# Moving the residual add to VectorE, the statistics to step 9 and the second normalisation into step 10

## The diff under test

The residual add leaves GpSimd: VectorE adds each half of x to x1 right behind the multiplication of that half, and waits for its own multiplication in between. Projection results that lie in the bank since the end of the step before are read ahead of the step's third bias addition, no longer behind it. The statistics move from the middle of step 10 to the end of step 9, and ScalarE's normalisation from the end of step 11 to the middle of step 10, ahead of the step's k half and of its last copy of transposed probabilities. Of the next batch's tasks, hT0 goes to the end of step 5, hT1 to the middle of step 8, q to step 9 and k to step 10.

```diff
--- before.py
+++ after.py
@@ -79,13 +79,14 @@
 
 STEPS = H
 AUX_PRO = ["hT0", "hT1", "q", "k"]
-AUX_MID = {0: "q1", 1: "k1", 2: "ytr2", 3: "v0", 5: "v1", 6: "ytr3", 7: "yT1", 9: "hT0", 10: "q", 11: "k",
+AUX_MID = {0: "q1", 1: "k1", 2: "ytr2", 3: "v0", 5: "v1", 6: "ytr3", 7: "yT1", 8: "hT1", 9: "q", 10: "k",
            12: "ytr0", 13: "h2T0", 14: "lg", 15: "pos"}
-AUX_END = {6: "yT0", 7: "pr0", 8: "pr1", 9: "hT1", 13: "h2T1", 14: "ytr1"}
+AUX_END = {5: "hT0", 6: "yT0", 7: "pr0", 8: "pr1", 13: "h2T1", 14: "ytr1"}
 POST = ["ytr2", "ytr3", "yT0", "yT1", "pr0", "pr1", "h2T0", "h2T1", "lg", "pos"]
 AHEAD = ["hT0", "hT1", "q", "k"]
 LONG = ["q", "k", "q1", "k1", "v0", "v1", "pr0", "pr1", "lg", "pos"]
-NORM_STEP = 11
+STATS_STEP = 9
+NORM_STEP = 10
 LAG = 2
 
 PV_PARTS = [[0], [1], [2, 3]]
@@ -351,7 +352,7 @@
                                  ).then_inc(last_gb_in, 16)
 
             def keep_x1(p):
-                sp.wait_ge(x1_done, p + 1)
+                sp.wait_ge(x1_done, 2 * (p + 1))
                 sp.dma_start(out[bass.ds(p * T, T), :].rearrange("(t p) c -> p t c", p=P), x1[:]).then_inc(x1_kept, 16)
 
 
@@ -698,6 +699,13 @@
                         copy_transposed(kind, *turned, 1)
                     if kind != "end":
                         exps(kind, b, i, (1,))
+                    if i == NORM_STEP and kind in ("loop", "last"):
+
+                        act.wait_ge(shift_step, 2 * b)
+                        for tt in range(TT):
+                            ins = nc.scalar.activation(rows[:, tt, 0:C], x1[:, tt, :], ACT.Identity, bias=shift[:, tt:tt + 1],
+                                                       scale=rstd[1][:, tt:tt + 1])
+                        ins.then_inc(normed[1], 1)
                     if part and part[2] == len(PV_PARTS) - 1:
                         copy_sums(kind, b, i, *part[:2])
                     for name in reads_of(kind, i, 0):
@@ -712,13 +720,6 @@
                     for name in reads_of(kind, i, 1):
                         if name not in LONG:
                             task(kind, b, name)
-                    if i == NORM_STEP and kind in ("loop", "last"):
-
-                        act.wait_ge(shift_step, 2 * b)
-                        for tt in range(TT):
-                            ins = nc.scalar.activation(rows[:, tt, 0:C], x1[:, tt, :], ACT.Identity, bias=shift[:, tt:tt + 1],
-                                                       scale=rstd[1][:, tt:tt + 1])
-                        ins.then_inc(normed[1], 1)
 
             each_batch(act, body)
 
@@ -818,8 +819,12 @@
                         dve.wait_ge(last_in, 32)
                     else:
                         dve.wait_ge(xr_in, 96 * (bb + 1))
-                    v.tensor_tensor(x1[:, 2 * i:2 * i + 2, :], aux[:, :].rearrange("p (u c) -> p u c", u=2),
+                    half = slice(2 * i, 2 * i + 2)
+                    v.tensor_tensor(x1[:, half, :], aux[:, :].rearrange("p (u c) -> p u c", u=2),
                                     mod_row[:, 0:1, :].to_broadcast([P, 2, C]), ALU.mult).then_inc(aux_free, 1)
+                    dve.wait_ge(aux_free, turn + 1)
+                    v.tensor_tensor(x1[:, half, :], x1[:, half, :], (xin if kind == "end" else h2)[:, half, :], ALU.add
+                                    ).then_inc(x1_done, 1)
                 elif name == "lg":
                     router_choice(bb, turn)
                 elif name == "pos":
@@ -950,22 +955,22 @@
                         add_bias(kind, b, i, (1,))
                     if i == 2 and kind in ("first", "loop"):
                         ln_stats(0, b + 1, xin, x_in, 16 * (b + 1))
-                    if i == 10 and kind != "first":
-                        if kind == "end":
-
-                            dve.wait_ge(aux_free, turn_of(kind, b, "pr1") + 1)
-                            v.tensor_tensor(x1[:], x1[:], xin[:], ALU.add).then_inc(x1_done, 1)
-                        ln_stats(1, b, x1, x1_done, b)
+                    early = [name for name in step_tasks(kind, i - 1, [AUX_END]) if name in LONG]
+                    for name in early:
+                        task(kind, b, name)
+                    if kind != "end":
+                        add_bias(kind, b, i, (2,))
+                    for name in reads_of(kind, i, 0):
+                        if name not in early:
+                            task(kind, b, name)
+                    for name in reads_of(kind, i, 1):
+                        task(kind, b, name)
+                    if i == STATS_STEP and kind != "first":
+                        ln_stats(1, b, x1, x1_done, 2 * b)
                         if kind == "end":
                             dve.wait_ge(rows_free, B)
                             modulate(B)
                             modulate_end(B)
-                    if kind != "end":
-                        add_bias(kind, b, i, (2,))
-                    for name in reads_of(kind, i, 0):
-                        task(kind, b, name)
-                    for name in reads_of(kind, i, 1):
-                        task(kind, b, name)
 
             each_batch(dve, body)
 
@@ -1030,10 +1035,6 @@
                     deviations(1, B)
                     pool.wait_ge(last_gb_in, 16 * TT)
                 else:
-                    pool.wait_ge(aux_free, turn_of(kind, b, "pr1") + 1)
-                    pool.wait_ge(xr_in, 96 * (p + 1))
-                    g.tensor_tensor(x1[:], x1[:], h2, ALU.add).then_inc(x1_done, 1)
-                    pool.wait_ge(x1_done, p + 1)
                     deviations(1, p + 1)
                     pool.wait_ge(rstd_done[1], p + 1)
                     g.tensor_tensor(shift[:], mv[1][:, :, 0], rstd[1][:], ALU.mult).then_inc(shift_step, 1)
```

## The computation

```python
mod = (_silu(c) @ wmod).reshape(8, 6, 1, -1)
sa, ca, ga, sb, cb, gb = (mod[:, i] for i in range(6))      # ga and gb are kept at least 0.25 from zero
h = _layernorm(x) * (1 + ca) + sa
qkv = h @ W_attn + b_attn                                   # q, k, v of 16 heads, D = 16
att = softmax(causal(q @ k.T / sqrt(D) + rel_bias))
x = x + ga * ((att @ v) @ W_proj + b_proj)                  # x1 in the kernel
h = _layernorm(x) * (1 + cb) + sb                           # h2 in the kernel
scores = softmax(h @ Wg.T)                                  # top 2 of 8 experts, weights summing to 1
x = x + gb * sum_over_experts(gates * lora_ffn(h))
```

## Baseline

| what | value |
|---|---|
| time, median of 3 | 1075.16 us (1074.92 to 1078.7) |
| profiled execution | 1077.83 us, span 1076.0 us |
| granted TensorE clock, mean | 0.936 |
| busy: PE / DVE / ACT / POOL | 85% / 60% / 56% / 38% |

### Its profile

The page is one execution under the profiler, slowest core; times in us unless marked ns, Lnnn a source line. Parts: engine busy times, 40 slices in busy tenths (PEclk is TensorE's granted clock), DMA queues, the critical chain, the costliest instruction groups (busy, mean ns, idle before and its releaser), DMA issues. The chain is left out here.

```text
span 1076.0 us, 22591 instructions
## 1 busy us (share of the span) xinstructions
PE 917.2 (85%) x6666; PEld 733.2 (68%) x6666; DVE 649.2 (60%) x2108; ACT 602.1 (56%) x1413; POOL 411.8 (38%) x409
## 2 busy tenths in 40 slices
PE   6687897997998997998989975148999999999996
PEld 3264575665665665765756654148999998999996
DVE  3785675765876776776767752244555555556553
ACT  2286676675775785775776750034445545545443
POOL 1043311512413333234123140405657656667545
PEclk9899898998999999998998995569999999999998
DMA  7788746746836846666466511476757747656443
GB/s 226 133 180 211 194 111 108 205 105 123 216 92 148 194 98 179 131 132 182 110 120 172 119 76 59 141 246 176 211 126 179 203 108 202 151 133 150 89 88 51
DMA packets 98049, 158.14 MB, mean 147 GB/s; under 512 B 12916, under 2 KB 58741, under 8 KB 97070
## 3 DMA queue, kind: packets, MB, share of 16 engines
q1 hardware_dynamic: 80862, 124.13, 46.6%
q0 software_dynamic: 17104, 33.10, 13.4%
HBM read 104.23 MB, written 65.76 MB: 158 GB/s over the span
## 5 line engine op out<-in xcount | busy, mean ns | idle before, releaser
L654 ACT ACTIVATE probs<-s_bank,neg_max 128x512 f32<-128x512 f32 (+3 forms) x512 | 254.9, 540 | 106.1 <-DVE neg_max L928 104.9
L928 DVE CUSTOM_DVE_ANT_0 s_bank<-s_bank,bias_w 128x512 f32<-128x512 f32 (+3 forms) x512 | 241.0, 511 | 43.3 <-PE s_bank L489 35.7
L510 PE MATMUL t_bank<-ident,probs 128*128 128x128 f32 x1280 | 213.3, 282 | 14.8 <-DVE probs_t L937 7.3
L489 PE MATMUL s_bank<-k_st,q_st 128*128 128x512 f32 (+3 forms) x512 | 175.2, 386 | 50.9 <-DMA k_st<-qk_d 25.3
L510 PEld LDWEIGHTS t_bank<-ident,probs 128*128 128x128 f32 x1280 | 148.2, 145 | 49.4 <-issue 15.8
L663 ACT COPY probs_t<-t_bank 128x512 f32<-128x512 f32 (+1 forms) x256 | 123.9, 484 | 66.5 <-PE t_bank L510 66.4
L1281 PE MATMUL h_bank<-x_hi,w_hi 128*128 128x256 f32 x560 | 158.4, 283 | 1.5 <-DVE x_lo L1399 1.5
L1281 PE MATMUL h_bank<-x_lo,w_hi 128*128 128x256 f32 x560 | 159.1, 284 | 0.0
L1345 ACT ACTIVATE silu<-h_bank,b 128x256 f32<-128x256 f32 x140 | 66.6, 476 | 165.2 <-PE h_bank L1281 165.2
L1281 PE MATMUL h_bank<-x_hi,w_lo 128*128 128x256 f32 x560 | 158.7, 283 | 0.0
L489 PEld LDWEIGHTS s_bank<-k_st,q_st 128*128 128x128 f32 x512 | 90.1, 196 | 97.0 <-ACT probs L654 55.0
(11 more groups left out here) (186 smaller groups left out, 1545.5 us busy)
## 6 DMA issues: line engine op xcount, KB each, us to landing
q_st<-qk_d SPq DMA_DIRECT2D x128, 128.0 KB, 4.7
k_st<-qk_d SPq DMA_DIRECT2D x128, 128.0 KB, 4.5
rows_d<-pad_d SPq DMA_DIRECT2D x24, 521.0 KB, 6.7
raw<-in_w_all SPq DMA_DIRECT2D x48, 256.0 KB, 3.4
tile_m<-rows_d SPq DMA_DIRECT2D x35, 265.0 KB, 4.0
tile_x<-rows_d SPq DMA_DIRECT2D x36, 256.0 KB, 3.4
qk_d<-part_hi SPq DMA_DIRECT2D x32, 256.0 KB, 3.9
qk_d<-part_lo SPq DMA_DIRECT2D x32, 256.0 KB, 4.7
```

What stands on the lines that cost most here:

```text
L489: mm = pe.matmul(s_bank[n % 4][:, col:col + w], q_st[m][:, hl, j * P:(j + 1) * P], k_st[m][:, hl // 2, 0:w], start=True, stop=True)
L510: mm = pe.transpose(t_bank[n % 2][:, col:col + P], probs[h % 4][:, src:src + P], k.ident[:])
L654: nc.scalar.activation(probs[i % 4][:, P_AT[j]:P_AT[j] + w], s_bank[(3 * i + slot) % 4][:, col:col + w], ACT.Exp, bias=neg_max[:, i % 4, j ...
L928: v.tensor_tensor_reduce(s, s, k.bias_w[:, i, T - w:T], -1.0, BIG, ALU.add, ALU.min, neg_max[:, i % 4, j:j + 1]).then_inc(biased, 1)
```

## Forecast, written ahead of the run

TensorE was taken as close to dense in a batch of about 75 us, apart from a few stops. The k gain, with h2's gain paid back in step 11, made 1.9 us times 7, 13 us less: 1062 us, range 1045 to 1078.

## On the chip

Run time stayed within half a per cent, up by 0.41%.

The changed kernel took 1079.51 us in the median of 20 runs, the kernel before 1075.67 us. The ratio is 1.0041, with a 95% interval of 1.0024 to 1.0058: slower by a little under half a per cent, clear of the noise. The profiled execution of the changed kernel took 1082.15 us, with a span of 1079.8 us at a granted clock of 0.935.

The account below looks back on a forecast made before the run.

Parts of the forecast that it names:

- k leaves for DRAM as soon as it is ready and lands about 2 us earlier: Next batch's k: its stores no longer wait 1.9 us for the queue issuing q's loads, so k lands about 2 us earlier.
- That is worth 1.9 us per batch: Start of the next batch's scores, where TensorE stood 3.44 us for k: about 1.9 us saved at each of seven boundaries.
- the 13 us of the forecast: Whole kernel: about 1.9 us per batch, times 7, 13 us less, giving 1062 us.
- h2 is ready early and its 1.14 us of waiting goes: Transposes of h2: h2 done some 3 us earlier, so TensorE's 1.14 us wait for GpSimd's modulation goes.
- TensorE pays about as much back in step 11, where its next transposes wait: Step 11: the late copy of transposed probabilities holds TensorE's next transposes, costing about the 1.14 us gained at h2.
- the forecast's two terms: TensorE's 1.14 us wait for h2 goes, and about as much is paid in step 11.
- VectorE's two adds: Steps 8 and 9 on VectorE: two adds of about 0.69 us each, a reason k itself is hardly earlier.
- The way to the other side: Normalisation in step 10 and longer VectorE step 9 cost 2 us over the queue's gain, seven times: 1089 us; slower 0.17.

## Looking back

### Why the prediction was wrong

The forecast was 1062 us, in a range of 1045 to 1078, faster; measured were 1079.5 us, a ratio of 1.0041 (1.0024 to 1.0058) to the kernel before, slower. The main cause is that in step 10 the statistics on VectorE and the normalisation on ScalarE both stand ahead of the copy of the summed values, and TensorE waits 2.77 us per batch for that copy; in six of seven batches it then runs for some 3 us at a granted clock of 0.50. With the normalisation moved behind the step's exponentials the kernel took 1067.3 us, with the statistics moved ahead of q's low half 1069.1 us, with both 1061.6 us (four runs on another chip, a ratio of 0.9894 to the kernel before there), and the wait fell to 0.82 us, 1.64 us and nothing.

- *k leaves for DRAM as soon as it is ready and lands about 2 us earlier.* Right, as far as the rows go, which show the issue and not the landing. k's stores were issued when its low half was done (398.8 us), with no wait for the queue; its loads went out 25.8 us behind the first projection (404.67 less 378.85), and 27.7 us behind it before (402.55 less 374.89): 1.8 us earlier.
- *That is worth 1.9 us per batch.* About right for the boundary that was read, too small for the mean. From the logits to VectorE's start in the next batch it took 13.1 us instead of 15.2 us there, and on the mean of six boundaries 12.6 us instead of 15.8 us: the wait read, 3.44 us, was the shortest of the four that the trace puts down to k. Up to the next first projection 45.0 us instead of 47.5 us remain. That the wait for k went whole, and not by 1.8 us alone, fits with TensorE itself coming to these scores 3.1 us later. With the new places of hT0, hT1, q and k put into the kernel before, alone, it took 1064.2 us, a ratio of 0.9886, and waits for k of 0.8 to 1.4 us stayed at four boundaries. So this part of the change gains 12.6 us by itself, and the other parts take more than that away. That 12.6 us is so near the 13 us of the forecast is in part luck: of the 13.8 us between the two profiled executions 8.9 us were gained up to the last batch's logits, the rest in the end pass and the experts' part, which the forecast did not count.
- *h2 is ready early and its 1.14 us of waiting goes.* Half right: the first transposes of h2 started without a wait, but the second now waited 0.82 us for ScalarE's copy of the first. From the start of the first to the logits it took 3.64 us instead of 2.64 us, so that hardly anything of the 1.14 us was left.
- *TensorE pays about as much back in step 11, where its next transposes wait.* This is the step that failed, a term mis-sized by a factor of two to three. The wait was not for the transposed probabilities but for the copy of the summed values, which also stands behind the normalisation. And the forecast counted the normalisation alone: it listed the statistics among VectorE's work but left out that, placed behind q's low half, they wait for ScalarE's high half first (1.75 us) and then hold the maxima of step 10 for another 1.8 us, so that ScalarE began its 2.07 us of normalisation after standing 2.66 us. From the first projection to the logits a batch took 31.6 us instead of 28.5 us: 3.1 us, where the forecast's two terms (1.14 us gone, as much paid back) sum to about nothing. About 0.7 us of it is the lower clock behind the stop, which the forecast did not have: in the one of six batches where the clock stayed up the stretch took 30.9 us.
- *VectorE's two adds.* They were named as a burden and were none: with the add back on GpSimd the kernel took 1081.9 us.
- *What was left out.* hT0 at the end of step 5 stands between v and the first projection, and that stretch grew from 17.1 us to 18.0 us.
- *The way to the other side* (the normalisation and the longer VectorE step hold the softmax ring by 2 us per batch more than the queue gives back) was named with the right mechanism, but priced too high, at 1089 us. In the batch shown the sum is 0.9 + 3.1 - 2.1 = 1.9 us of loss. Over six batches the mean is only 0.5 us (76.4 against 76.0 us from first projection to first projection), because the boundaries of the kernel before vary from 46.1 to 49.9 us and most of them gave back more than the one shown.

### What to carry to other kernels

Work put into the middle of an in-order engine costs what stands behind it, not its own length: look for the first thing behind it that another engine waits for, and add up what now stands ahead of that on every engine of the chain (here 1.8 us of statistics and 2.07 us of normalisation, of which 2.77 us reached TensorE). Here there was free time ahead of an operation that waits for another engine, and none behind it: the same statistics cost 10 us of the kernel's time behind q's low half and fitted into the wait ahead of it. And an exposed wait is worth no more than the distance to the next engine's own limit: of 3.44 us of waiting for k the boundary shown gave back about 2. A new stop can cost more than its length: look at the granted clock behind it.

### What the runs showed of the hardware

The turn of the loop is not free. In the changed kernel VectorE stood 3.7 to 4.0 us between a batch's last router operation and the first bias addition of the next where the loop turns (4.00 us, put down to "issue", in the batch shown), and 0.14 us where the loop is left and the code runs straight on:

```profile
573.18 0.16 DVE L790 TENSOR_TENSOR gates<-gexp,gates 128x4 f32<-128x4 f32 x1
573.48 0.70 DVE L933 CUSTOM_DVE_ANT_0 s_bank<-s_bank,bias_w 128x512 f32<-128x512 f32 x1
```

In the kernel before the same gap is 3.5 to 3.9 us, and in the batch shown it is put down to scores that TensorE had computed before (417.20 us, 0.48 us long, against a start at 418.60). Ahead of this gap stands the router's work, 9.1 us from the logits on without a k wait; in none of the eight traces is a boundary where the loop turns shorter than 12.8 us from the logits to VectorE's start. The Trainium skill, in "Runtime: NRT & Kernel Launch", section "Instruction fetch mechanics", says that a taken branch to a target outside the instruction memory's present window has to fetch it by DMA before execution goes on. The two sizes, 4.00 and 0.14 us, agree with that; no run here shows the fetch itself.

The second thing is TensorE's clock behind a stop. Behind 2.77 us of waiting in step 10 the granted clock fell to 0.50 within 2 us in six of seven batches, and in four the products took 1.94 us; behind 0.82 us (normalisation moved) and 1.64 us (statistics moved) at the same place it stayed at 1.00, and they took 1.07 us.

The third is the clock in the short end pass, which runs with little work. These rows give, for stretches of the two profiled executions, the length, the busy time (and count of instructions) of TensorE's matmuls, its weight loads, VectorE, ScalarE and GpSimd, then the granted clock, the DMA share and the rate in GB/s; first the kernel before, then the changed one:

```profile
635.00:645.00 10.00, 6.88 (x75) 3.91 (x73) 2.76 (x7) 2.90 (x6) 7.06 (x9) 1.00 0.38 148
645.00:650.00 5.00, 3.65 (x12) 2.78 (x11) 0.00 (x0) 1.17 (x2) 1.34 (x2) 0.57 0.37 142
650.00:656.00 6.00, 5.22 (x15) 3.79 (x13) 0.69 (x1) 0.00 (x0) 0.00 (x0) 0.50 0.32 80
```

```profile
642.00:650.00 8.00, 5.91 (x68) 3.45 (x68) 1.58 (x4) 2.71 (x6) 5.60 (x8) 1.00 0.37 142
650.00:655.00 5.00, 2.84 (x13) 2.01 (x12) 0.68 (x2) 1.17 (x2) 2.52 (x3) 0.83 0.53 203
655.00:661.00 6.00, 4.56 (x18) 3.40 (x16) 2.01 (x3) 0.00 (x0) 0.00 (x0) 0.86 0.46 66
```

After a stretch with TensorE busy about seven tenths of the time the clock fell to its lower level, 1.2 GHz (0.50), and in the kernel before both output projections of the pass ran at it; in the changed kernel it fell later against them, and the second ran at 2.4 GHz. The two projections took 8.9 us in the one and 6.7 us in the other by their rows (647.58 to 656.46, 653.61 to 660.34), which is most of the 3.1 us that the changed kernel's end pass was shorter.
